# Eight turning jobs for the last layer's weights, at the opening of the second attention instead of in a stage of their own

## What was changed

The stage `transpose_weights` is gone. `last_weights` sets up the same transposes as eight jobs: four for the gate and up weights (six pieces each, into two PSUM banks, then one copy and one subtraction of 704 columns), and four for the down weight (4, 4, 2 and 2 pieces, then one copy and one subtraction of 512, 512, 256 and 256 columns). The second attention runs these jobs as the first thing on TensorE, ScalarE and VectorE. The turned weights `wgu` and `wd` are allocated ahead of that attention and held through it; the attention's output tile `o` is put where `fw` lies. Blank lines of the diff are left out.

```diff
--- before.py
+++ after.py
@@ -464,7 +464,8 @@
 def attention(nc, tag, X, stats, ident, ident_b, query_parts, key_parts, v_dram, mask, maskT, woT, bo, exact_mask, relu,
-              load_x, projection=None, key_inputs=None, keys_at=None, keys_room=0, prefetch=None):
+              load_x, projection=None, key_inputs=None, keys_at=None, keys_room=0, prefetch=None, last_layer=None, last_at=None):
@@ -504,7 +505,11 @@
         nparts = sb("nparts", [P, 2, TPB, 3, H], BF16)
         nT = sb("nT", [3 * H, 2, BLK], BF16)
         rsum, cn, cnT = sb("rsum", [P, H]), sb("cn", [P, D]), sb("cnT", [P, KC, P])
-        wo, bos, o = sb("wo", [P, KC, D]), sb("bo", [P, D]), sb("o", [P, TPB, D])
+        wo, bos = sb("wo", [P, KC, D]), sb("bo", [P, D])
+        if last_layer is None:
+            o = sb("o", [P, TPB, D])
+        else:
+            o = nc.alloc_sbuf_tensor_at(tag + "o", [P, TPB, D], F32, offset=last_at)
         PS = pb("PS", [P, 8, BLK])
         S2, CX, Y0, Y1, S1 = PS[:, 0:3], PS[:, 3], PS[:, 4], PS[:, 5], PS[:, 6:8]
         Y0b = Y0.bitcast(BF16)
@@ -516,6 +521,9 @@
             (load_for_keys, load_for_values, store_values, store_key_parts, wait_keys_stored, project_keys,
              project_values, take_keys, take_values, split_keys, split_context, keys_stored, values_stored, keys_taken,
              values_taken) = first_keys(nc, keys_at, keys_room, sem, PS, key_parts, v_dram)
+        with_weights = last_layer is not None
+        if with_weights:
+            turn_weights, weights_high, weights_low, wait_weight_banks = last_weights(ident, *last_layer, sem, PS)
         key_parts = key_parts[0 if with_keys else 1]
         w_loaded, v_clear, rest_clear, ones_set, k_ones, written = (
@@ -899,6 +907,9 @@
                 if with_keys and place < len(VALUES_AMONG.get(n, ())):
                     project_values(e, VALUES_AMONG[n][place])
+            if with_weights:
+                turn_weights(e)
+                wait_weight_banks(e)
             if with_keys:
                 project_keys(e)
                 e.wait_ge(keys_taken, 4)
@@ -1016,6 +1027,8 @@
                     wait_mask(e, G // NU2)
                 e.activation(S2[:, G % 3, :], mask_of(G), ACT.Copy).then_inc(filled, 1)
+            if with_weights:
+                weights_high(e)
             e.wait_ge(x_loaded[0], 16)
             load_mask1(e, 0, 0)
             if with_keys:
@@ -1140,6 +1153,8 @@
                 e.wait_ge(x_ready, T + 1)
                 tile_stats(e, X, stats, T).then_inc(x_stats, 1)
+            if with_weights:
+                weights_low(e)
             q_measure(e, 0)
             q_norms(e, 0)
             if with_keys:
@@ -1871,47 +1886,47 @@
             out(MB - 1, 1)
-def transpose_weights(nc, ident, fw, wgu, wd):
-    with ExitStack() as ctx:
-        sem = ctx.enter_context(stage_semaphores(nc, "w_"))
-        gu, dn = fp4_weights(fw)
-        tp = ctx.enter_context(nc.psum_tensor("w_tp", [P, 8, BLK], F32))
-        tp_ready, high_ready, low_ready = sem("tp_ready"), sem("high_ready"), sem("low_ready")
-        jobs = []
-        for s in range(2):
-            for f in range(FIC):
-                n = P if f < FIC - 1 else LAST
-                for c in range(KC):
-                    jobs.append((gu[0:n, s * FIC + f, c * P:(c + 1) * P], P, n,
-                                 wgu[:, :, c, s * FI + f * P:s * FI + f * P + n]))
+def last_weights(ident, fw, wgu, wd, sem, PS):
+    gu, dn = fp4_weights(fw)
+    turned, high_ready, low_ready = sem("w_turned"), sem("w_high"), sem("w_low")
+    jobs = []
+    for s in range(2):
         for c in range(KC):
-            for f in range(FIC):
-                n = P if f < FIC - 1 else LAST
-                jobs.append((dn[:, c, f * P:f * P + n], n, P, wd[0:n, :, f, c * P:(c + 1) * P]))
-        block = ctx.enter_context(nc.Block())
-        @block.tensor
-        def _(e):
-            for i, (src, m, n, _) in enumerate(jobs):
-                if i >= 8:
-                    e.wait_ge(low_ready, i - 7)
-                e.transpose(tp[0:m, i % 8, 0:n], src, ident[0:src.shape[0], 0:src.shape[0]]).then_inc(tp_ready, 1)
-        @block.scalar
-        def _(e):
-            for i, (_, m, n, out) in enumerate(jobs):
-                e.wait_ge(tp_ready, i + 1)
-                e.activation(out[:, 0], tp[0:m, i % 8, 0:n], ACT.Copy).then_inc(high_ready, 1)
-        @block.vector
-        def _(e):
-            for i, (_, m, n, out) in enumerate(jobs):
-                e.wait_ge(high_ready, i + 1)
-                e.tensor_tensor(out[:, 1], tp[0:m, i % 8, 0:n], out[:, 0].bitcast(F32), ALU.subtract
-                                ).then_inc(low_ready, 1)
-            e.wait_ge(low_ready, len(jobs))
+            i = len(jobs)
+            jobs.append((PS[:, 2 * i:2 * i + 2].rearrange("p a t -> p (a t)")[:, 0:FI],
+                         [wgu[:, part, c, s * FI:(s + 1) * FI] for part in range(2)],
+                         [(f * P, gu[0:min(P, FI - f * P), s * FIC + f, c * P:(c + 1) * P]) for f in range(FIC)]))
+    for i, fs in enumerate(((0, 1), (2, 3), (4,), (5,))):
+        n = min(P, FI - fs[0] * P)
+        jobs.append((PS[0:n, 2 * i, 0:len(fs) * D],
+                     [wd[0:n, part, fs[0]:fs[-1] + 1, :].rearrange("p f d -> p (f d)") for part in range(2)],
+                     [(a * D + c * P, dn[:, c, f * P:f * P + n]) for a, f in enumerate(fs) for c in range(KC)]))
+    def turn(e):
+        for i, (bank, _, pieces) in enumerate(jobs):
+            if i >= 4:
+                e.wait_ge(low_ready, i - 3)
+            for at, piece in pieces:
+                rows = piece.shape[0]
+                mm = e.transpose(bank[:, at:at + rows], piece, ident[0:rows, 0:rows])
+            mm.then_inc(turned, 1)
+    def high(e):
+        for i, (bank, parts, _) in enumerate(jobs):
+            e.wait_ge(turned, i + 1)
+            e.activation(parts[0], bank, ACT.Copy).then_inc(high_ready, 1)
+    def low(e):
+        for i, (bank, parts, _) in enumerate(jobs):
+            e.wait_ge(high_ready, i + 1)
+            e.tensor_tensor(parts[1], bank, parts[0].bitcast(F32), ALU.subtract).then_inc(low_ready, 1)
+    def wait_banks(e):
+        e.wait_ge(low_ready, len(jobs))
+    return turn, high, low, wait_banks
 LEAD = 3
@@ -1921,7 +1936,7 @@
 FLOOR = 1.25 * HALF_STEP
-def fp4_feed_forward(nc, X, stats, ident, fw, y):
+def fp4_feed_forward(nc, X, stats, ident, wgu, wd, y):
@@ -1934,8 +1949,6 @@
         sem = ctx.enter_context(stage_semaphores(nc, "f_"))
-        wgu, wd = sb("wgu", [P, 2, KC, 2 * FI], F32R), sb("wd", [P, 2, FIC, D], F32R)
-        transpose_weights(nc, ident, fw, wgu, wd)
         rstd, shift, norm_ready, ln_vector, ln_scalar = layer_norm(nc, sb, sem, stats, "f_")
         src, v, binade = sb("src", [P, 2, WIDE]), sb("v", [P, 2, WIDE]), sb("binade", [P, 2, WIDE], BF16)
         amax, inv, scale = (sb(n, [P, 2, WIDE // QB]) for n in ("amax", "inv", "scale"))
@@ -2253,10 +2266,12 @@
                       fw_at, w1_at + NE * KC * FE * 4 - fw_at, load_w1)
             mixture_of_experts(nc, X, x_at, stats, ident, xn_dram, acc_dram, a["wgT"], W1, w1_at, w1_loaded,
                                a["w2T"], a["w3T"], fw, a["w_gate"], a["w_up"], a["w_down"])
+        wgu = ctx.enter_context(nc.sbuf_tensor("wgu", [P, 2, KC, 2 * FI], F32R))
+        wd = ctx.enter_context(nc.sbuf_tensor("wd", [P, 2, FIC, D], F32R))
         attention(nc, "a1_", X, stats, ident, ident_b, query_parts, key_parts, a["ctx"],
                   a["mask1"].rearrange("b o (t p) s -> (b o t) p s", p=P), a["mask1T"], a["wo1T"], a["bo1"],
-                  True, True, load_sum)
-        fp4_feed_forward(nc, X, stats, ident, fw,
+                  True, True, load_sum, last_layer=(fw, wgu, wd), last_at=fw_at)
+        fp4_feed_forward(nc, X, stats, ident, wgu, wd,
                          out.rearrange("b (t p) d -> (b t) p d", p=P))
```

## What the kernel has to compute

```python
x = x + _L0_xattn_ref(_layernorm(x), ctx, ctx, mask, w_q, ..., b_o)
x = x + _L0_ffn_ref(_layernorm(x), Wg, W1, W2, W3)
x = x + _L1_xattn_ref(_layernorm(x), ctx, ctx, mask, wo_w, wo_b)
x = x + _L1_ffn_ref(_layernorm(x), w_gate, w_up, w_down)

def _L1_ffn_ref(x, w_gate, w_up, w_down):   # w_gate, w_up: (704, 256), w_down: (256, 704)
    def fp4_linear(x, w):
        return einsum('bsk,nk->bsn', fp4_quant_dequant(x), fp4_quant_dequant(w))
    gate = fp4_linear(x, w_gate)
    y = fp4_linear(x, w_up)
    h = silu(gate) * y
    return fp4_linear(h, w_down)
```

## The kernel as it stood

| what | value |
|---|---|
| time, median of 3 runs | 1493.09 us (1488.74 to 1495.29) |
| profiled execution: its time, its span | 1491.32 us, 1489.5 us |
| TensorE matmuls, busy | 1246.4 us (84%) |
| VectorE, busy | 987.8 us (66%) |
| ScalarE, busy | 715.7 us (48%) |
| GpSimd, busy | 529.2 us (36%) |
| mean granted TensorE clock | 0.902 |

### Its profile

One profiled execution on the slowest core, in us unless ns is written; L12 is line 12 of the kernel. 1 busy time (PEld: TensorE's weight loads), 2 busy tenths in 40 slices (PEclk: granted clock), 3 DMA queues, 4 the chain that ended last, 5 costly groups with the idle time before them and its releaser, 6 DMA issues. The chain is left out here.

```text
span 1489.5 us, 26604 instructions
## 1 busy us (share of the span) xinstructions
PE 1246.4 (84%) x7225; PEld 919.5 (62%) x7249; DVE 987.8 (66%) x3809; ACT 715.7 (48%) x1321; POOL 529.2 (36%) x545
## 2 busy tenths in 40 slices
PE   5765999997554999999999722599999959999997
PEld 3332555546543888888888611345555558999997
DVE  6365888825496555555555352788887269999995
ACT  4444888884105332232323233388888744443442
POOL 5251443520032445444544322213443303233231
PEclk9978999996586999999999955599999979999998
DMA  7747535202812333333333367434431000000000
GB/s 217 164 145 207 118 88 118 58 2 93 303 64 73 50 50 52 51 52 49 49 49 49 43 171 172 125 89 97 107 98 37 2 1 15 15 19 19 15 19 18
DMA packets 101583, 117.81 MB, mean 79 GB/s; under 512 B 23493, under 2 KB 85869, under 8 KB 101101
## 3 DMA queue, kind: packets, MB, share of 16 engines
q1 hardware_dynamic: 84672, 96.17, 24.1%
q0 software_dynamic: 13824, 18.88, 7.9%
q10 hardware_dynamic: 2988, 1.58, 0.5%
HBM read 78.42 MB, written 37.39 MB: 78 GB/s over the span
## 5 line engine op out<-in xcount | busy, mean ns | idle before, releaser
L1093 DVE CUSTOM_DVE_ANT_0 a_PS<-a_PS,a_raw 128x154 f32<-128x154 f32 x1024 | 292.0, 350 | 89.9 <-PE a_PS L811 88.0
L1060 ACT ACTIVATE a_E<-a_PS 128x512 f32<-128x512 f32 x320 | 188.6, 592 | 55.3 <-PE a_PS L850 33.5
L811 PEld LDWEIGHTS a_PS<-a_K,a_QS 96*128 96x128 bf16 x1024 | 83.7, 102 | 166.4 <-DVE a_rmax L1093 84.6
L811 PE MATMUL a_PS<-a_K,a_QS 96*128 96x154 bf16 x1024 | 140.9, 245 | 41.9 <-DVE a_rmax L1093 26.9
L1689 POOL DMA_INDIRECT acc_dram<-e_y,e_row_out x72 | 114.0, 1583 | 169.1 <-DVE e_y L1823 160.5
L1093 DVE DVE_READ_ACCUMULATOR2_ANT a_rmax<- 128x1 f32 x1024 | 144.3, 141 | 0.0
L1751 PE MATMUL e_yp<-m_W,e_hidT 128*128 x576 | 136.4, 380 | 0.8 <-ACT e_hidT L1786 0.8
L1751 PEld LDWEIGHTS e_yp<-m_W,e_hidT 128*128 128x128 f32 x576 | 103.8, 190 | 12.4 <-issue 1.2
L1732 PE MATMUL e_h<-e_W1high,e_xgT 128*128 x288 | 109.6, 422 | 1.0 <-DVE e_xgT L1809 1.0
L1732 PE MATMUL e_h<-e_W2high,e_xgT 128*128 x288 | 102.5, 397 | 6.8 <-DVE e_W2low L1803 6.8
L1786 ACT ACTIVATE e_hidT<-e_ht 128x512 f32<-128x512 f32 x72 | 43.1, 598 | 129.1 <-PE e_ht L1742 129.1
(11 more groups left out here) (270 smaller groups left out, 2921.5 us busy)
## 6 DMA issues: line engine op xcount, KB each, us to landing
query_parts<-a_parts SPq DMA_DIRECT2D x96, 128.0 KB
a_QS<-query_parts SPq DMA_DIRECT2D x48, 192.0 KB, 3.0
a_QS<-query_parts SPq DMA_DIRECT2D x48, 128.0 KB, 3.0
a_raw<-in_mask SPq DMA_DIRECT2D x14, 308.0 KB, 4.6
X<-in_x SPq DMA_DIRECT2D x4, 1024.0 KB, 11.4
W<-in_w1T SPq DMA_DIRECT2D x8, 512.0 KB, 7.3
xn_dram<-r_xn SPq DMA_DIRECT2D x8, 512.0 KB, 3.0
m_W<-in_w2T SPq DMA_DIRECT2D x8, 512.0 KB, 10.2
```

Source lines behind the costliest of these rows:

```text
L811: mm = e.matmul(S1[:, v % 2, i * SK:(i + 1) * SK], QS[0:ROWS, k, h, t * P:(t + 1) * P], K[0:ROWS, b % 2, h, :], start=(i == 0), stop=True, ...
L1060: e.activation(E[:, g % 2, j + 1, :], S2[:, G % 3, :], ACT.Exp).then_inc(exp_done, 1)
L1093: mx = e.tensor_tensor_reduce(s, s, M1[:, k, t, :], 1.0, -3e38, ALU.add, ALU.max, rmax[:, k, t, h:h + 1])
```

## Measured

Change in run time: -0.37%.

| kernel | median | runs | ratio to the kernel before |
|---|---|---|---|
| before | 1490.59 us (1488.74 to 1495.29) | 12 | |
| changed | 1485.49 us (1478.30 to 1491.27) | 12 | 0.9963, 95% interval 0.9947 to 0.9979 |

The account below looks back on a forecast made before the run. The path was taken to run through VectorE, then two stage boundaries with the turning of the weights between them. -9.7 + 2.4 = -7.3 us, from 1493.1 to 1485.8, taken as 1485.2 for a possible clock rise; range 1480.5 to 1490.

Parts of the forecast that it names:

- the stage lies on the path with nothing beside it: Second attention's end to the feed-forward's first VectorE instruction: nothing else runs there, so removing the stage takes off 9.7 us.
- the jobs run in the 6.5 us: Second attention's opening: VectorE, ScalarE and TensorE stand until X's first quarter lands, so 6.5 us are free for the 36 transposes.
- they stick out by 2.4 us: Second attention's opening: transposes estimated at 8.2 us free ScalarE at about 870.4, not 868.0, so its chain slides 2.4 us.
- The order: Second attention's opening: ScalarE issues the loads of mask and keys only once free, ahead of the square root's table load.
- nothing downstream gives it back: After the second attention's opening: nothing seen that would give back the 2.4 us slide.
- the start from 1493.1: Whole kernel: the time before the change, 1493.1 us, from which the forecast subtracts.
- a fall of 7.3 to 7.9 us: Whole kernel: -9.7 + 2.4 = -7.3 us gives 1485.8; allowing for a clock rise, 1485.2 was taken.
- The further 0.6 us: Opening's transposes: if the clock rises under them, up to 1.5 us less; 1485.2 taken in place of 1485.8.
- the strongest way to the other side: Whole 8.7 us adds to the opening, feed-forward's first products run at 1.2 GHz some 4 us longer: 1496 us; slower 0.04.

## Looking back

### Why the prediction was right in direction and time, and a little too hopeful in the gain

The main cause: the stage that turned the last layer's weights stood alone on the path between the last statistics of the second attention and the layer norm of the feed-forward. There, 11.09 us became 1.45, which is 9.64 us off the path; with the stage put back alone, beside the moved jobs, the boundary took 11.10 us again and the kernel 1494.21 us against 1489.23 for the kernel before. The eight jobs take 3.44 us back at the attention's opening, where they outlast the load of X. Net 6.2 us; measured 5.1 by medians and 5.5 (3.1 to 7.9) by the ratio, and 6.4 (4.2 to 8.8) by the ratio of a second set of runs.

- *That the stage lies on the path with nothing beside it, 9.7 us.* Right: 9.64 in all six profiles without it. With the stage gone, the jobs left out and the weights filled by GpSimd where it disturbs nothing, the kernel was 7.9 us faster (5.2 to 10.6).
- *That the jobs run in the 6.5 us in which VectorE, ScalarE and TensorE waited for X, and stick out behind.* Right. With the four larger jobs alone (the down weight's left out) they stick out so little that the opening costs 0.08 us, and the kernel took 1479.58 us against 1489.23. The down weight's four jobs are what is paid for.
- *That they stick out by 2.4 us.* The term was too small: it measured 3.44 at the first query transposes. TensorE took 9.01 us for the 36 transposes, 0.25 each, estimated at 8.2 and at 8.7 at most. ScalarE issued its mask 9.10 us after X's first load in place of 6.48, 2.6 later; the issue of the keys' loads took 4.73 us in place of 4.32, and another 0.3 us passed before the table load. The order was right: with these loads issued ahead of the jobs the table load came 0.9 us earlier and then waited for VectorE's variance.
- *That nothing downstream gives it back.* Right: the first scores were late by 3.50 us.
- *That the start from 1493.1 and a fall of 7.3 to 7.9 us lead to 1485.2 us.* The time came out at 1485.49, but that it came so near is partly luck, since the start was high: three runs gave 1493.09, twelve gave 1490.59. The marks in the traces give a gain of 6.2 us where the sum had 7.3; the opening's price makes up 1.0 of that. The further 0.6 us, taken off for a clock that might rise under the transposes, had nothing behind it: the clock stayed at 0.50 through their 9.0 us. The other 1.1 us down to the 5.1 of the medians lie within the interval of the ratio; how much of them the clock took later is not shown.
- *That, on the strongest way to the other side, the feed-forward's products might run at 1.2 GHz for some 4 us longer.* In part: in both profiles of the changed kernel the feed-forward's first six tiles took 1.3 to 1.4 us longer. The granted clock rose 15.1 and 15.0 us after that stage's first instruction, against 13.6 before, and fell to 0.50 once more behind its rise (0.86 on average from 1227 to 1239 us of the first profile). In a kernel with the same feed-forward, and only ScalarE's loads moved, they took 49.23 us, 0.3 less than before. So the order of the work alone does not bring it.

What stays open is the clock. In the attention's loop TensorE's granted clock rose from 0.50 (1.2 GHz) to 1.00 (2.4 GHz) 4.1 us after the first scores in the kernel before, 8.8 and 8.7 in the two profiles of the changed kernel, 8.9 with the loads moved, and 9.6 and 11.5 in the two kernels with no jobs at all; but 3.7 with jobs and stage and 3.8 with four jobs, which both hold the turned weights through the attention. None lies between 4.1 and 8.7: in all eight profiles TensorE was busy without a break for more than 4 us from the first scores and then stood shortly for VectorE's maxima. Where the clock had risen by then, it stayed up; where it had not, TensorE stood 0.22 us at 4.5 us, and the rise came 4.0 to 6.8 us after that. Where it rose late, the next blocks took 49.0 to 50.5 us; where early, 47.3 to 47.5. Two kernels with the jobs have it early and two without them late, so neither the jobs nor the held weights decide it by themselves. Of the six profiles without the old stage five have it late, of the two with the stage neither; that the late rise is chance, or that it comes with the stage's going, is not shown, nor how often it comes in the kernel before, of which there is one profile. Of single runs only the mean granted clock is known, and by and large it goes with the time: the changed kernel's 12 runs reach from 1491.27 us at 0.899 to 1478.30 at 0.906.

The Trainium skill, "TensorE: Matmul & The Clock Gate", Part 1, says that the window in which the chip looks at activity is free-running: "it doesn't reset when your kernel starts". By that the moment of the rise may differ between kernels that do the same work, as the 8.8 and 3.7 us above do. The page lets that moment vary by half a microsecond either way; in this stretch, where TensorE is not busy without a break, it differs by up to 7.8 us, and the measurement decides.

### What to carry to other kernels

A small preparing stage between two large ones cost its whole length (8.7 us here, from the first transpose to the last subtraction) and a barrier (0.9 us); moved to where its engines wait for a load, it cost only what outlasts that load, so size what is moved by the gap: four of the eight jobs fitted into 6.5 us for 0.08 us, all eight cost 3.44. Where the other four could go for nothing was not tried. Count on each engine what stands queued behind the moved work, transfers that it issues included. In a kernel whose single runs spread by 0.9%, read a gain of 0.4% from marks in the two traces, and don't lay what is left of a single pair of profiles to the change.

### What was not expected of the hardware

A VectorE instruction on 128x8 elements took 6.34 us instead of 0.17 while GpSimd filled a large tile: it started 1.1 us into a fill of 4.79 us and ended with the second fill, of 2.67 us, that followed. With the fill moved elsewhere the same instruction took 0.17 us. Four VectorE instructions of the same size with two tensor inputs (TENSOR_TENSOR), which ran beside the first fill just ahead of it, took 0.16 to 0.17 us each, and eight statistics beside GpSimd's fills in the other openings kept their 2.7 us. The Trainium skill, "SBUF — State Buffer", section "Who interferes with whom", says that VectorE and GpSimd share a port pair, that against a VectorE instruction in a two-port mode whichever issues first has it for the whole instruction while the other fully blocks, and counts tensor_scalar, the form that stood here, among those that can enter such a mode. The trace agrees, with 6.34 us against 0.17, and shows that the wait reached over two fills in a row.

A busy TensorE did not always bring the clock up. In both profiles of the changed kernel and in the one with ScalarE's loads moved, the granted clock stayed at 0.50 through 9.0 us of transposes without a break; with the old stage put back beside the jobs it rose only 8.5 us after the first of them, and in the stage of its own, before the change, 6.2 us after. Behind the first scores of the attention it rose within 3.7 to 4.1 us in three profiles. So in this kernel a rise of the clock within a short stretch of moved work was nothing to count on.
